# A graph and linear-attention layer with an int8 product: the right-hand matrix fetched once, its column maxima, products and clips on GpSimd, six ring slots

**Trace summary.** How to read it: one execution, slowest core, us unless ns; L and a number is a source line. 1 busy time by engine, 2 the same in 40 slices (tenths; PEclk the granted TensorE clock), 3 DMA queues, 4 the chain that set the end, 5 groups by cost and what they waited for, 6 DMA issues and landing times.

```text
span 201.2 us, 3444 instructions
## 1 busy us (share of the span) xinstructions
PE 181.7 (90%) x1342; PEld 164.9 (82%) x1342; DVE 136.9 (68%) x250; ACT 96.6 (48%) x169; POOL 14.2 (7%) x31
## 2 busy tenths in 40 slices
PE   7799999999999597396999999999992979999994
PEld 7698988988999575286999889999992857899763
DVE  2779726999600599666147998561837859989874
ACT  2286012792010780500155929744699939793000
POOL 3000000012100011014010002100000000000002
PEclk9999999999999969878799999999999699999999
DMA  4999999999999999979999999999988175900002
GB/s 113 337 416 422 301 340 359 366 336 345 311 409 366 362 420 404 404 288 423 368 296 267 383 399 396 302 361 425 417 279 327 57 235 212 386 7 3 0 0 78
DMA packets 9826, 59.96 MB, mean 298 GB/s; under 512 B 1506, under 2 KB 1906, under 8 KB 3154
## 3 DMA queue, kind: packets, MB, share of 16 engines
q1 hardware_dynamic: 7700, 48.08, 63.2%
q0 software_dynamic: 1888, 10.89, 16.9%
q10 hardware_dynamic: 224, 0.79, 1.4%
HBM read 58.96 MB, written 0.40 MB: 295 GB/s over the span
## 4 chain that ended last, share of the span: by engine, by line
PE 42%; DMA 22%; DVE 19%; ACT 13%; issue 2%; SPq 1%; ACTq 0%; DVEq 0%
PE bank L884 17%; DMA ring<-weights 12%; DVE w_lo L512 9%; DMA rhs_stage<-rhs 6%; PE bank L900 5%; PE bank L902 5%; PE bank L901 5%; DMA rhs_stage<-rhs_cols 5%; DVE ramax L597 3%; ACT rhs_q L356 3%; ACT rhs_stage L354 3%; PE bank L1102 3%; DVE rhs_stage L613 2%; ACT kvz L427 2%; ACT w_hi L348 2%
## 5 line engine op out<-in xcount | busy, mean ns | idle before, releaser
L512 DVE TENSOR_TENSOR w_lo<-ring,w_hi 128x1024 fp32r<-128x1024 f32 (+2 forms) x41 | 46.7, 1192 | 16.2 <-ACT w_hi L348 16.1
L348 ACT ACTIVATE w_hi<-ring 128x1024 fp32r<-128x1024 f32 (+2 forms) x41 | 40.2, 1032 | 14.1 <-DMA ring<-weights 13.7
L884 PEld LDWEIGHTS bank<-xnT,ring 128*128 128x128 f32 x384 | 43.4, 192 | 2.2 <-issue 1.3
L884 PE MATMUL bank<-xnT,ring 128*128 128x96 f32 x384 | 44.5, 276 | 0.5 <-ACT xnT L360 0.2
L900 PE MATMUL bank<-w_hi,y_parts 128*128 128x512 f32 x48 | 20.5, 427 | 6.8 <-DVE w_lo L512 6.8
L900 PE MATMUL bank<-w_hi,v_parts 128*128 128x256 f32 (+1 forms) x48 | 16.7, 347 | 4.8 <-DVE v_parts L754 3.6
L901 PE MATMUL bank<-w_lo,y_parts 128*128 128x512 f32 x48 | 20.0, 417 | 0.0
L902 PE MATMUL bank<-w_hi,y_parts 128*128 128x512 f32 x48 | 20.0, 417 | 0.0
L900 PEld LDWEIGHTS bank<-w_hi,y_parts 128*128 128x128 f32 x48 | 9.7, 203 | 9.4 <-DVE w_lo L512 5.1
L901 PE MATMUL bank<-w_lo,v_parts 128*128 128x256 f32 (+1 forms) x48 | 15.9, 330 | 0.0
L902 PE MATMUL bank<-w_hi,v_parts 128*128 128x256 f32 (+1 forms) x48 | 15.8, 329 | 0.0
(11 more groups left out here) (191 smaller groups left out, 240.4 us busy)
## 6 DMA issues: line engine op xcount, KB each, us to landing
ring<-weights SPq DMA_DIRECT2D x44, 1024.0 KB, 8.7
rhs_stage<-rhs_cols POOLq DMA_DIRECT2D x4, 1024.0 KB, 9.1
rhs_stage<-rhs POOLq DMA_DIRECT2D x4, 1024.0 KB, 8.5
ring<-weights SPq DMA_DIRECT2D x2, 512.0 KB, 7.0
x_rows<-row_vectors POOLq DMA_DIRECT2D x2, 384.0 KB, 12.7
rinv<-rhs_scales POOLq DMA_DIRECT2D x1, 512.0 KB, 4.8
x_rows<-x_in SPq DMA_DIRECT2D x2, 192.0 KB, 3.2
rhs_stage<-row_vectors ACTq DMA_DIRECT2D x1, 384.0 KB, 8.9
```

What stands on the lines that cost most here:

```text
L348: A.activation(w_hi[:, u % PART_BUFS, cs], unit(u)[:, cs], ACT.Copy).then_inc(ev("w_high"), 1)
L512: V.tensor_tensor(w_lo[:, u % PART_BUFS, cs], unit(u)[:, cs], w_hi[:, u % PART_BUFS, cs], ALU.subtract).then_inc(ev("w_low"), 1)
L884: ins = T.matmul(tiles(banks[j // TPB])[:, j % TPB, :], slot(w, q)[:, ((j % 2) * KT + k) * P:((j % 2) * KT + k + 1) * P], src[:, k, :], st ...
```

**Starting point.**

- time before, median of 3 (us): 203.84 (203.69 to 208.32)
- profiled execution: its time, its span (us): 202.93, 201.2
- TensorE busy: 181.7 us (90%)
- VectorE busy: 136.9 us (68%)
- ScalarE busy: 96.6 us (48%)
- GpSimd busy: 14.2 us (7%)
- moved by DMA: 59.96 MB, mean 298 GB/s
- chain that ended last: PE 42%, DMA 22%, DVE 19%, ACT 13%

**Computes.**

```python
xn = layernorm(x)
x = x + gnn(xn, edges, wq, wk, wv, wiq, wik, wiv, wo) + mix(xn, qkv_w, out_w, w1, w2)
lhs = layernorm(x)
lhs_scale = max(max(abs(lhs), axis=1), 1e-12) / 127
rhs_scale = max(max(abs(rhs), axis=0), 1e-12) / 127        # one for each column of rhs
q_lhs = clip(round(lhs / lhs_scale), -127, 127)
q_rhs = clip(round(rhs / rhs_scale), -127, 127)
x = x + (q_lhs @ q_rhs) * lhs_scale * rhs_scale
```

**Modification.**

`rhs` is laid out so that the eight row blocks of a column are neighbours, and each block of 256 columns is fetched once. VectorE takes the maximum over the eight neighbours, GpSimd's `partition_all_reduce` the maximum over the 128 partitions, in place and with the result on all of them, so that the way through DRAM goes. VectorE makes the scales and their inverses for the 256 columns; GpSimd multiplies; ScalarE rounds and writes the old order of blocks; GpSimd clips. The first block is asked for as soon as the low part of the normalised rows is there, not after the edge matrix. ScalarE's table for the exponentials is loaded earlier, by a small activation. The memory that is freed makes a sixth ring slot; the slot of a split weight is refilled when VectorE has made its low part, and `v_parts` shares the memory of `y_parts`.

```diff
-RING = 5
+RING = 6
@@ sync engine
-            with sp.Fori(1, CHUNKS // RING) as r:
-                for s in range(RING):
-                    sp.wait_ge(ev("chunk_done"), r * RING + (s + 1 - RING))
-                    sp.dma_start(ring[:, s, :], ...
+            for c in range(RING, CHUNKS):
+                used = USED_BY[c - RING]
+                if used in SPLIT:
+                    sp.wait_ge(ev("w_low"), UNIT0[used] + 2 * (c - RING - FIRST[used]) + 2)
+                else:
+                    sp.wait_ge(ev("chunk_done"), c - RING + 1)
+                sp.dma_start(ring[:, c % RING, :], weights[c]).then_inc(ev(f"slot_full{c % RING}"), 16)
@@ GpSimd
+            def max_partitions(c):
+                pool.wait_ge(ev("rhs_pmax"), c + 1)
+                t = rhs_max(c)
+                pool.partition_all_reduce(t, t, P, bass.bass_isa.ReduceOp.max).then_inc(ev("rhs_amax"), 1)
+            def scale_rhs(c):
+                pool.wait_ge(ev("rhs_inv"), c + 1)
+                st = rhs_stage[:, c % 2, :].rearrange("p (n k) -> p n k", k=KT)
+                pool.tensor_tensor(st, st, rinv[:, c % 2, :].unsqueeze(2).to_broadcast([P, QUARTER, KT]), ALU.mult)\
+                    .then_inc(ev("rhs_scaled"), 1)
+            def clip_rhs(c):
+                pool.wait_ge(ev("rhs_rounded"), c + 1)
+                pool.tensor_scalar(rhs_q[:, c, :], rhs_q[:, c, :], INT8_MAX, -INT8_MAX, ALU.min, ALU.max)\
+                    .then_inc(ev("rhs_clipped"), 1)
+            pool.wait_ge(ev("ln_low"), 1)
+            pool.dma_start(rhs_stage[:, 0, :], rhs[0]).then_inc(ev("rhs_full0"), 16)
             ...
+            max_partitions(0)
+            pool.wait_ge(ev("edge_ps"), 1)
+            pool.dma_start(rhs_stage[:, 1, :], rhs[1]).then_inc(ev("rhs_full1"), 16)
+            scale_rhs(0)
             ...
+            pool.wait_ge(ev("rhs_rounded"), 1)
+            pool.dma_start(rhs_stage[:, 0, :], rhs[2]).then_inc(ev("rhs_full0"), 16)
             ...
+            clip_rhs(0)
+            max_partitions(1)
+            scale_rhs(1)
+            max_partitions(2)
+            pool.wait_ge(ev("rhs_rounded"), 2)
+            pool.dma_start(rhs_stage[:, 1, :], rhs[3]).then_inc(ev("rhs_full1"), 16)
+            scale_rhs(2)
+            clip_rhs(1)
+            max_partitions(3)
             ...
+            clip_rhs(2)
+            scale_rhs(3)
+            clip_rhs(3)
@@ ScalarE (places)
             high_weights(4, 8)
+            round_rhs(0)
             act.wait_ge(ev("mk_neg"), 1)
             ...
             high_weights(14, 16)
+            round_rhs(1)
             act.wait_ge(ev("kv_zero"), 1)
             ...
+            round_rhs(2)
+            high_weights(22, 24)
             deviation(2)
-            round_rhs(1)
+            A.activation(warm[:, 3:4], eps[:, :], ACT.Exp).then_inc(ev("warm"), 1)
             ...
-            round_rhs(2)
+            round_rhs(3)
             act.wait_ge(ev("chunk_done"), chunk_count("k2", 3))
             add_bias((0, 1), 1, k2T, "bik", "k2T")
-            round_rhs(3)
@@ VectorE (places)
+            def scale_columns(c):
+                dve.wait_ge(ev("rhs_amax"), c + 1)
+                sc = rscale[:, c * QUARTER:(c + 1) * QUARTER]
+                V.tensor_scalar(sc, rhs_max(c), ABSMAX_FLOOR, 1.0 / INT8_MAX, ALU.max, ALU.mult)\
+                    .then_inc(ev("rhs_scale"), 1)
+                dve.wait_ge(ev("rhs_scale"), c + 1)
+                V.reciprocal(rinv[:, c % 2, :], sc).then_inc(ev("rhs_inv"), 1)
+            duplicates(0)
+            duplicates(1)
+            max_rhs(0)
+            duplicates(2)
             ...
-            low_weights(0, 8)
+            low_weights(0, 2)
+            scale_columns(0)
+            low_weights(2, 8)
             ...
             low_weights(10, 14)
-            max_rhs(0)
             max_rhs(1)
             features_begin(mqT[:, :, :], negT[:, :, :], "mqT", "mq")
             low_weights(14, 16)
             features_end(mqT[:, :, :], expT[:, :, :], "mq")
-            max_rhs(2)
-            max_rhs(3)
-            scale_columns()
+            scale_columns(1)
             ...
+            max_rhs(2)
             dve.wait_ge(ev("kv_zero"), 1)
             ...
+            scale_columns(2)
             for b, (j0, j1) in enumerate(PAIRS):
                 dve.wait_ge(ev("num_ps"), b + 1)
             ...
             low_weights(16, 24)
-            scale_rhs(0)
-            scale_rhs(1)
+            max_rhs(3)
             ...
-            clip_rhs(0)
+            scale_columns(3)
             affine_T((2, 3), ln2T, "g2", "be2", "ln2_tr", "ln2T")
-            scale_rhs(2)
-            clip_rhs(1)
-            scale_rhs(3)
-            clip_rhs(2)
```

More of the change, by code:

```diff
@@ L76 @@
 CHUNKS = _n
+USED_BY = [max((w for w in ORDER if FIRST[w] <= c), key=FIRST.get) for c in range(CHUNKS)]
 COLS = ["bq", "bk", "bv", "biq", "bik", "biv", "mqb", "g1", "be1", "g2", "be2"]
@@ L82, with build @@
 NCOLS = COL_B1 + 1
-def build(nc, x, weights, rhs, rhs_cols, cols, row_vectors, edge_cols, edge_rows, etw, out):
-    assert CHUNKS % RING == 0
+def build(nc, x, weights, rhs, cols, row_vectors, edge_cols, edge_rows, etw, out):
     with ExitStack() as ctx:
@@ L103, in build @@
         y_parts = sb("y_parts", [P, KT, 2, P], F32R)
-        v_parts = sb("v_parts", [P, KT, 2, P], F32R)
+        v_parts = y_parts
         rhs_stage = sb("rhs_stage", [P, 2, CHUNK])
@@ L153, in build @@
         lscale = sb("lscale", [N, 4])
[L154 to L158, removed]
+        rinv = sb("rinv", [P, 2, QUARTER])
+        rscale = sb("rscale", [P, D])
         q8T = sb("q8T", [P, KT, N], BF16)
@@ L171, in build @@
         y1_rows = kf_rows
-        mvb_rows = rscale[:, :]
+        mkb_rows, mvb_rows = (rhs_q[0:N, c, :].bitcast(F32) for c in (2, 3))
         ediag, far, esum, ecodef, absent, mtmp, ecode_bits = (yT[0:N, i, :] for i in range(7))
@@ L184, in build, with rhs_max @@
         src_hot = late[:, E // 2:E // 2 + EC * N // 2].bitcast(BF16).rearrange("p (c n) -> p c n", c=EC)
-        dst_val = rhs_stage[:, 0, 0:EC * N // 2].bitcast(BF16).rearrange("p (c n) -> p c n", c=EC)
-        mkb_rows = rhs_stage[0:N, 1, 0:D]
+        dst_val = rhs_stage[:, 1, 0:EC * N // 2].bitcast(BF16).rearrange("p (c n) -> p c n", c=EC)
+        def rhs_max(c):
+            return rhs_q[:, c, 0:HALF].bitcast(F32)
         base_rows, ln2_rows, ln2T = x_rows, xn_rows, yT
@@ L243, in _ @@
                 sp.dma_start(ring[:, s, :], weights[s]).then_inc(ev(f"slot_full{s}"), 16)
-            with sp.Fori(1, CHUNKS // RING) as r:
-                for s in range(RING):
-                    sp.wait_ge(ev("chunk_done"), r * RING + (s + 1 - RING))
-                    sp.dma_start(ring[:, s, :], weights[bass.ds(r * RING + s, 1)].rearrange("a p n -> (a p) n"))\
-                        .then_inc(ev(f"slot_full{s}"), 16)
+            for c in range(RING, CHUNKS):
[5 more added lines that the diff above has]
+                sp.dma_start(ring[:, c % RING, :], weights[c]).then_inc(ev(f"slot_full{c % RING}"), 16)
             for c in range(4):
@@ L277, in _ @@
             pool.tensor_copy(edge_f[:, :, :], edge_i[:, :, :]).then_inc(ev("edge_f"), 1)
-            pool.wait_ge(ev("edge_ps"), 1)
-            pool.dma_start(rhs_stage[:, 0, :], rhs_cols[0]).then_inc(ev("rhs_full0"), 16)
+            def max_partitions(c):
[13 more added lines that the diff above has]
+            pool.dma_start(rhs_stage[:, 0, :], rhs[0]).then_inc(ev("rhs_full0"), 16)
             pool.wait_ge(ev("ln_done"), 2)
@@ L283, in _ @@
             pool.dma_start(xn_rows[:, :], row_vectors[4], accum_op=ALU.add).then_inc(ev("xn_outb"), 16)
-            pool.wait_ge(ev("kf_rows"), 2)
-            pool.dma_start(rhs_stage[:, 1, :], rhs_cols[1]).then_inc(ev("rhs_full1"), 16)
+            max_partitions(0)
+            pool.wait_ge(ev("edge_ps"), 1)
+            pool.dma_start(rhs_stage[:, 1, :], rhs[1]).then_inc(ev("rhs_full1"), 16)
             pool.dma_start(base_rows[:, :], row_vectors[2], accum_op=ALU.add).then_inc(ev("base"), 16)
+            scale_rhs(0)
             pool.wait_ge(ev("mk_feat"), 1)
             pool.memset(kv_ext, 0.0).then_inc(ev("kv_zero"), 1)
[L289 to L294, removed]
+            pool.wait_ge(ev("rhs_rounded"), 1)
+            pool.dma_start(rhs_stage[:, 0, :], rhs[2]).then_inc(ev("rhs_full0"), 16)
             pool.wait_ge(ev("base"), 16)
             pool.dma_start(base_rows[:, :], row_vectors[3], accum_op=ALU.add).then_inc(ev("base"), 16)
[L298 to L306, removed]
+            clip_rhs(0)
[7 more added lines that the diff above has]
+            max_partitions(3)
             pool.wait_ge(ev("y1_rows"), 2)
@@ L309, in _ @@
             pool.dma_start(base_rows[:, :], y1_rows[:, :], accum_op=ALU.add).then_inc(ev("base"), 16)
-            pool.wait_ge(ev("rhs_rounded"), 2)
-            pool.dma_start(rhs_stage[:, 1, :], rhs[3]).then_inc(ev("rhs_full1"), 16)
+            clip_rhs(2)
```

(42 more changed lines are left out.)

**Outcome.** The edit cost 4.9% of the run time.

The changed kernel takes 214.14 us (212.87 to 215.75 in four runs) against 204.38 us; the ratio is 1.049, with a 95% interval from 1.039 to 1.060. It is slower by about 10 us, where 7 us less had been forecast. The profiled execution took 215.75 us, its span is 213.7 us. Runs over 1.5% above the fastest of their kernel are slow ones and are left out of the ratios and their intervals, while the times in us are medians of all runs.

The account below looks back on a forecast made before the run. It took TensorE and full DMA engines to bound the kernel up to about 67 us, and waits for rhs maxima and transfers from 71 to 93.6 us; 203.84 - 6 - 3 + 2 gave about 197 us, range 191.5 to 205.

Parts of the forecast that it names:

- The term for GpSimd's in-order chain of all-reduce, product and clip: GpSimd running all-reduce, product, clip in order four times, with ScalarE and VectorE waiting behind: 2 us given back.
- the right waits: ScalarE waits for the second product before copying kv blocks, VectorE for the third all-reduce before the denominators; 2 us together.
- Its case for the other side: An all-reduce of some 15 us delays mv rows, kv copies and denominators; end near 210 us; slower by over 2%: 0.19.
- 9 us for the maxima, the transfers and the table load: 6 us off at 71 to 93.6 us ahead of the mv rows, 3 us off at the softmax's rounding and table load.
- 6 us had been forecast: Between 71 and 93.6 us, one maximum left before the mv rows: 6 us off, capped by TensorE's 6.3 us of idleness.
- The estimate: GpSimd's product over 2048 columns, from its 717 ns sum over 256 columns: at most 5.7 us.

**Why the prediction was wrong.**

- **The main cause: GpSimd changes eight times between the all-reduce and elementwise operations, and a change stops it for 6 to 9 us.** Six of the eight show as such a gap, and at the other two it had to wait for VectorE anyway. With the all-reduces replaced by elementwise operations of about the same length, and nothing else altered, the kernel took 193.24 instead of 214.14 us. With the all-reduces kept and the products and clips moved back to VectorE, so that no change stands between them, it took 191.40 us. Set into the old kernel where GpSimd was idle, each change showed a gap of 7.4 to 8.8 us and two operations of a kind none.
- **The step that failed.** The term for GpSimd's in-order chain of all-reduce, product and clip was 2 us given back. The prediction had no row for the all-reduce and assumed 6 us for it. The operation takes 1.09 us; the change ahead of it took up to 9.2 us and the one behind it 7.1 to 8.6 us, and with the changes and all-reduces gone the kernel was 20.9 us faster. The prediction added durations of operations and had no term for what lies between them. It did name the right waits: ScalarE's kv copies behind the second product, and VectorE behind the third all-reduce. Its case for the other side, an all-reduce of about 15 us and an end near 210 us, had the size, the places and nearly the time (214 us) right, but with a chance of 0.19 and by another mechanism; that it came so near is in part luck.
- **The gain was there.** The prediction took off 9 us for the maxima, the transfers and the table load that stand on the chain. Without the all-reduces and their gaps the changed kernel takes 0.946 of the old one's time, 11 us less, and with products and clips on VectorE 0.939. TensorE was then busy for all of 71 to 93.6 us at a granted clock of 1.00 (2.4 GHz), where it had been busy for 16.3 of 22.6 us at 0.86. The row of that stretch with products and clips on VectorE:

```profile
71.00:93.60 22.60, 22.60 (x153) 20.59 (x153) 20.14 (x21) 11.35 (x17) 3.53 (x3) 1.00 1.01 385
```

- **How it was lost.** Some of TensorE's rows before (kv product, next product over the heads, scores), and after (two waits for low parts, scores):

```profile
93.60 3.10 PE bank L987 x16
100.84 1.78 PE bank L996 x16
139.79 1.60 PE L1028 MATMUL bank<-negT,expT 64*96 64x96 f32 x32
```

```profile
119.64 0.50 PE L899 MATMUL bank<-w_hi,y_parts 128*128 128x512 f32 x1 [2.17 <-DVE w_lo L532]
122.47 0.50 PE L899 MATMUL bank<-w_hi,y_parts 128*128 128x512 f32 x1 [1.17 <-DVE w_lo L532]
153.24 2.88 PE L1027 MATMUL bank<-negT,expT 64*96 64x96 f32 x32 [3.82 <-ACT negT L350]
```

  The kv product starts at 90.75 us after the change, against 93.60 before: still ahead, by 2.9 us, where 6 us had been forecast; the all-reduce that its rows wait for began 8.76 us after the maximum was there. The next product over the heads starts at 104.91 against 100.84: TensorE stood 8.55 us because ScalarE's kv copies stand in order behind the second rounding, and that behind GpSimd's second product, which began 7.12 us after the all-reduce. After standing, this product took 3.36 us instead of 1.78; the mean granted clock from 104.9 to 108.3 us was 0.58, mostly the lower level of 1.2 GHz. Then TensorE waited 2.17 and 1.17 us for low parts that VectorE made late, held up by GpSimd's third product and second clip. The scores start on TensorE at 153.24 against 139.79 us, after 3.82 us of waiting for the biases behind the fourth rounding, with another change of 7.01 us ahead of it on GpSimd. The end moves by about as much in the profiled spans (213.7 against 201.2 us).
- **Left out: the rounding's stride.** The second pass writes the old order of blocks and so reads every eighth element; it takes 3.97 us instead of 1.91. The prediction counted the rounding as before. In the changed kernel this cost 8 to 10 us (206.34 us without it; 7.8 us by the medians, about 10 by the ratios). With GpSimd's gaps gone it cost under 3 us (193.24 against 190.55), which is not clear of the noise. The Trainium skill, "SBUF — State Buffer", section "Door 1: The DMA port swizzle", says that each access that passes on to another 16-byte line pays for it. Here two elements read in turn lie 32 bytes apart, and the two durations agree with it.
- **Left out: the reciprocals.** VectorE now inverts 128 x 256 scales, 1.75 us each, four times. Before it was one of 0.20 us on 8 columns. These 7.0 us take more than half of the 11.9 us that VectorE saves by giving up products (2.29 us each) and clips (0.68 us each).
- **Held: the product on GpSimd.** The estimate was at most 5.7 us; it measured 3.75 us, against 2.29 on VectorE.
- **Open.** What the single fetch, the sixth slot and the earlier table load bring each in the 12 us that remain as gain was not tried apart.

**What to carry to other kernels.**

Before giving GpSimd a library operation such as a partition all-reduce, look at what stands beside it on GpSimd: here the operation took 1.09 us and a change to or from elementwise work 6 to 9 us, while transfers and a memset between two all-reduces cost no change. Keep the kinds apart, all-reduces on GpSimd and products elsewhere, or put the change where nobody waits. Where engines work in order, one late engine makes other costs weigh more: the strided rounding cost 8 to 10 us behind the gaps and under 3 us without them.

**What the runs showed of the hardware.**

- A change of kind on GpSimd takes 6.2 to 9.2 us. In the trace it is a pair of MODIFY_POOL_CONFIG on GpSimd's sequencer (0.36 us at most) and behind it idle time put down to "issue", so the busy time by engine (GpSimd 19%) does not show it. It starts as soon as the operation before it is done and does not wait for the next one's input: the third pair came at 77.3 us and the fourth at 87.3 us, within 0.3 us of the end of the clip and of the all-reduce before them, though the inverse scales that the product after the fourth needs were ready only at 89.5 us.
- VectorE and GpSimd get in each other's way. While GpSimd's product ran from 114.75 for 3.76 us, one low part on VectorE took 4.81 us instead of 1.22, and an operation with one input of 96 x 1024 (L546) took 3.26 instead of 0.69 us under the first product:

```profile
54.32 3.75 POOL L289 TENSOR_TENSOR rhs_stage<-rhs_stage,rinv 128x2048 f32<-128x2048 f32 x1 [7.52 <-issue]
...
55.36 3.26 DVE L546 TENSOR_SCALAR kvz<-ln_rows 96x1024 f32<-96x1024 f32 x1
```

  The Trainium skill, "SBUF — State Buffer", section "SBUF: two separate sides", says that the two engines share a pair of ports, which a GpSimd operation holds for a whole instruction, with a VectorE operation that has two inputs in SBUF, as the low parts have, blocked meanwhile, or the other way round. 4.81 us is close to a wait for the rest of the product and then 1.22 us, which agrees. GpSimd was slower beside VectorE too: the clip that started at 73.14 us, while VectorE made low parts, took 3.94 us, and the one at 140.81 us, with VectorE idle, 1.88 us. In the run with products and clips on VectorE no low part took more than 1.23 us.
